# Row scores in two double banks, column scores in three single ones, small products in both rings

**Trace summary.** The page is one execution under the profiler, slowest core; times in us unless marked ns, Lnnn a source line. Parts: engine busy times, 40 slices in busy tenths (PEclk is TensorE's granted clock), DMA queues, the critical chain, the costliest instruction groups (busy, mean ns, idle before and its releaser), DMA issues. The chain is left out here.

```text
span 2512.8 us, 34220 instructions
## 1 busy us (share of the span) xinstructions
PE 2274.7 (91%) x11776; PEld 1093.3 (44%) x11776; DVE 1809.0 (72%) x3172; ACT 1721.5 (69%) x3107; POOL 401.3 (16%) x631
## 2 busy tenths in 40 slices
PE   2989898989999998989898989999897999999999
PEld 1333333333333333333333333333332788888887
DVE  1787878767784778687658767787871777777776
ACT  1377667657764676676547656766665888888887
POOL 3001010101101010101010101101001333333331
PEclk9999999989995899899869989999996999999999
DMA  7144251505333242516041505245110111111111
GB/s 142 14 58 62 40 88 28 87 25 79 53 50 57 46 61 42 72 34 95 18 60 41 87 16 87 41 61 70 37 35 27 53 62 61 52 45 55 61 48 45
DMA packets 63695, 137.64 MB, mean 55 GB/s; under 512 B 14880, under 2 KB 26272, under 8 KB 63392
## 3 DMA queue, kind: packets, MB, share of 16 engines
q1 hardware_dynamic: 60064, 133.90, 29.0%
q10 hardware_dynamic: 3456, 1.57, 0.4%
HBM read 57.31 MB, written 22.02 MB: 32 GB/s over the span
## 5 line engine op out<-in xcount | busy, mean ns | idle before, releaser
L463 DVE TENSOR_REDUCE h_half_nmax<-h_s_ps 128x1 f32<-128x512 f32 x2048 | 1287.8, 684 | 464.4 <-PE h_s_ps L705 451.5
L618 ACT ACTIVATE h_probs<-h_st_ps 128x512 f32<-128x512 f32 x2048 | 1086.4, 600 | 472.9 <-PE h_st_ps L842 468.5
L842 PE MATMUL h_st_ps<-h_qrep,h_krep 51*128 51x512 f32 x2048 | 699.7, 474 | 88.8 <-ACT h_probs L618 57.1
L705 PE MATMUL h_s_ps<-h_krep,h_qrep 48*128 48x512 f32 x2048 | 680.7, 495 | 106.9 <-DVE h_half_nmax L463 83.8
L705 PEld LDWEIGHTS h_s_ps<-h_krep,h_qrep 48*128 48x128 f32 x2048 | 281.4, 195 | 738.1 <-DVE h_half_nmax L463 633.1
L696 PE MATMUL h_pv<-h_probs,h_vT 128*32 128x512 f32 x4096 | 587.4, 648 | 0.0
L842 PEld LDWEIGHTS h_st_ps<-h_qrep,h_krep 51*128 51x128 f32 x2048 | 303.7, 195 | 321.7 <-ACT h_probs L618 202.6
L1364 PE MATMUL o_s<-o_k,o_q 128*128 128x512 f32 x768 | 224.5, 428 | 8.4 <-DVE o_q L1185 5.8
L1364 PE MATMUL o_pv<-o_pT,o_vT 128*128 128x512 f32 x768 | 208.1, 406 | 0.8 <-ACTq L1291 0.8
L1179 DVE TENSOR_TENSOR o_pT<-o_t,o_pT 128x512 fp32r<-128x512 f32 x256 | 164.5, 685 | 47.4 <-ACT o_pT L1316 44.9
L360 POOL TENSOR_SCALAR h_nparts<-h_nmax 128x16 bf16<-128x16 f32 x64 | 16.4, 256 | 1135.2 <-DVE h_nmax L471 1135.2
(11 more groups left out here) (108 smaller groups left out, 1255.5 us busy)
## 6 DMA issues: line engine op xcount, KB each, us to landing
h_krep<-h_kp SPq DMA_DIRECT2D x96, 256.0 KB, 9.3
h_qrep<-h_qp SPq DMA_DIRECT2D x192, 128.0 KB, 12.3
x_res<-out_dram SPq DMA_DIRECT2D x32, 512.0 KB, 3.4
num<-av SPq DMA_DIRECT2D x128, 64.0 KB
rrep<-rden_dram SPq DMA_DIRECT2D x16, 512.0 KB
out_dram<-o_y SPq DMA_DIRECT2D x16, 512.0 KB
h_x_in<-out_dram SPq DMA_DIRECT2D x15, 512.0 KB, 3.4
out_dram<-h_y SPq DMA_DIRECT2D x15, 512.0 KB, 2.7
```

The lines of the kernel that those rows point to most:

```text
L463: reduce = nc.vector.tensor_reduce(half_nmax[:, c, column:column + 1], s_ps[bank(n + r)][:, :], AX.X, ALU.max, negate=True)
L618: nc.scalar.activation(probs[g % 2][:, j, :], st_ps[bank(n)][:, :], ACT.Exp, scale=1.0 / CH ** 0.5).then_inc(exp_done, 1)
L705: nc.tensor.matmul(s_ps[bank(n)][:, :], qrep[par][rows, th, m, tile * P:(tile + 1) * P], krep[par][rows, m, c * HALF:(c + 1) * HALF], star ...
L842: nc.tensor.matmul(st_ps[bank(n)][:, :], krep[par][rows, quad * 2 + m, st * P:(st + 1) * P], qrep[par][rows, th, quad * 2 + m, :], start=T ...
```

**Old kernel.**

| | us |
|---|---|
| median of 3 runs | 2512.8 (2506.13 to 2544.38) |
| profiled execution, own time | 2514.53 |
| profiled execution, span | 2512.8 |
| TensorE matmul busy in the span | 2274.7 (91%) |
| VectorE | 1809.0 (72%) |
| ScalarE | 1721.5 (69%) |
| GpSimd | 401.3 (16%) |
| mean granted TensorE clock | 0.948 of full |

**Computes.**

```python
def _L0_conv_ref(x, gn_w, gn_b, qkv_w, qkv_b, proj_w, proj_b):   # 8 heads; _L1 is alike
    h = group_norm_32(x) * gn_w[:, None] + gn_b[:, None]
    qkv = jnp.einsum('oc,bct->bot', qkv_w, h) + qkv_b[:, None]
    ch = C // NUM_HEADS
    qkv = qkv.reshape(B * NUM_HEADS, 3 * ch, T)
    q, k, v = (qkv[:, :ch], qkv[:, ch:2 * ch], qkv[:, 2 * ch:])
    scale = 1.0 / jnp.sqrt(jnp.sqrt(jnp.asarray(ch, q.dtype)))
    w = jnp.einsum('bct,bcs->bts', q * scale, k * scale)
    w = jax.nn.softmax(w.astype(jnp.float32), axis=-1)
    a = jnp.einsum('bts,bcs->bct', w, v).reshape(B, C, T)
    return xr + jnp.einsum('oc,bct->bot', proj_w, a) + proj_b[:, None]
```

**Change tried.** Row scores go to two slots of two adjacent banks each: the two products of a pair (`r` = 0 and 1) fill one slot, are signalled once, and one VectorE operation takes both maxima, over 1024 columns in all. Column scores keep three single banks. The `misc` bank is gone. Small products read by ScalarE take a turn in the ring of column banks, those read by VectorE (average, values, output) a turn in the ring of row slots; values and output are then made and read for 1024 columns at a time. In TensorE's order both row pairs of a group now stand before the second two column products. Normalisation to `h` and the cast of keys and queries to their leading part go from ScalarE to GpSimd, one operation over 1024 columns each.

```diff
-    AVG, K0, K1, MAX1, Q0, Q1, V0, V1, MAX0, O0, O1 = 0, 3, 4, 5, 6, 7, 8, 11, 13, 14, 15
+    AVG, K0, K1, MAX1, Q0, Q1, V, MAX0, O = 0, 3, 4, 5, 6, 7, 8, 13, 14
+    FOR_ACT = (K0, K1, MAX1, Q0, Q1, MAX0)
-    BANKS = 3
+    COLUMN_BANKS = 3
+    ROW_SLOTS = 2
...
+    def places(last):
+        columns, rows = {}, {}
+        for s in range(4):
+            for k in range(GROUPS):
+                for j in range(QUAD):
+                    columns[s, k, j] = len(columns)
+                if (k in FOR_ACT if s % 2 == 0 else k in (MAX1, MAX0)) and not (last and s == 3 and k == MAX0):
+                    columns[s, k, "other"] = len(columns)
+                for c in range(2):
+                    if not (last and s == 3 and k + LEAD >= GROUPS):
+                        rows[s, k, c] = len(rows)
+                if s % 2 == 0 and k in (AVG, V, O):
+                    rows[s, k, "other"] = len(rows)
+        return columns, rows
...
-        s_ps = [psum(f"s_ps{i}", [P, HALF]) for i in range(BANKS)]
-        st_ps = [psum(f"st_ps{i}", [P, HALF]) for i in range(BANKS)]
+        s_ps = [psum(f"s_ps{i}", [P, 2, HALF]) for i in range(ROW_SLOTS)]
+        st_ps = [psum(f"st_ps{i}", [P, HALF]) for i in range(COLUMN_BANKS)]
         pv_ps = psum("pv", [P, HALF])
-        misc = psum("misc", [P, HALF])
...
     # GpSimd
+                nc.gpsimd.tensor_scalar(h[:, :], x_in[:, :], co[:, 2:3], co[:, 3:4], ALU.mult, ALU.add).then_inc(h_ready, 1)
...
             def split(n, which):
                 pool.wait_ge(evacuated, n)
-                split_parts(nc.gpsimd, own, which)
+                own.done(nc.gpsimd.tensor_copy(parts[which][:, 0, :], full[which][:, :]))
+                own.done(nc.gpsimd.tensor_tensor(parts[which][:, 1, :], full[which][:, :], parts[which][:, 0, :].bitcast(F32),
+                                                 ALU.subtract))
...
     # VectorE
-                for r in range(2):
-                    column = th * MH + r * MP + pair % MP
-                    dve.wait_ge(scores_ready, n + r + offset + 1)
-                    reduce = nc.vector.tensor_reduce(half_nmax[:, c, column:column + 1], s_ps[bank(n + r)][:, :],
-                                                     AX.X, ALU.max, negate=True)
+                dve.wait_ge(rows_ready, n)
+                reduce = nc.vector.tensor_reduce(half_nmax[:, c, th, :, pair % MP], s_ps[slot][:, :, :],
+                                                 AX.X, ALU.max, negate=True)
...
     # ScalarE
-            def leading(which, c):
-                cols = slice(c * HALF, (c + 1) * HALF)
-                own.mark(nc.scalar.copy(parts[which][:, 0, cols], full[which][:, cols]))
-
-            def normalise(c):
-                cols = slice(c * HALF, (c + 1) * HALF)
-                nc.scalar.activation(h[:, cols], x_in[:, cols], ACT.Identity, bias=co[:, 3:4],
-                                     scale=co[:, 2:3]).then_inc(h_ready, 1)
...
     # TensorE
+                for r in range(2):
+                    rows = slice(r * ROWS, r * ROWS + KS)
+                    product = nc.tensor.matmul(s_ps[slot][:, r, :], qrep[par][rows, th, m, tile * P:(tile + 1) * P],
+                                               krep[par][rows, m, c * HALF:(c + 1) * HALF], start=True, stop=True)
+                product.then_inc(rows_ready, 1)
...
                     for k in range(GROUPS):
                         if k % TILES == 0:
                             pe.wait_ge(mrow_dma, 32 * (2 * s + k // TILES + 1))
                         column_scores(k, 0)
                         scores_ahead(k, 0)
+                        scores_ahead(k, 1)
                         column_scores(k, 1)
                         if not (first and s == 0 and k == 0):
                             products(k - 1)
-                        scores_ahead(k, 1)
-                        in_shared_bank(k)
+                        if (s, k, "other") in columns:
+                            for_act(k)
+                        if (s, k, "other") in rows:
+                            for_dve(k)
```

More of the change, by code:

```diff
@@ L109, in many_heads, with freed @@
     LEAD = 12
-    AVG, K0, K1, MAX1, Q0, Q1, V0, V1, MAX0, O0, O1 = 0, 3, 4, 5, 6, 7, 8, 11, 13, 14, 15
+    AVG, K0, K1, MAX1, Q0, Q1, V, MAX0, O = 0, 3, 4, 5, 6, 7, 8, 13, 14
+    FOR_ACT = (K0, K1, MAX1, Q0, Q1, MAX0)
     STATS = 8
     PAIRS = 2 * B // 2
-    BANKS = 3
-    STEP = 2 * UNITS
+    COLUMN_BANKS = 3
+    ROW_SLOTS = 2
     CONSTS = 6
[L119 to L125, removed]
+    def places(last):
[12 more added lines that the diff above has]
+        return columns, rows
+    COLUMNS, ROWS_USED = (len(order) for order in places(False))
+    def freed(n):
+        same = [m for m in range(-COLUMN_BANKS, n) if (m if m >= 0 else m + COLUMNS) % COLUMN_BANKS == n % COLUMN_BANKS]
+        return same[-1] + 1 + COLUMN_BANKS
     ctx = ExitStack()
@@ L370, in _ @@
             pool.sem_inc(coef_ready, -1)
+            split(1, "k")
+            split(2, "q")
+            pool.sem_inc(evacuated, -2)
             split_max(1, 0)
@@ L457, in maximum, with output @@
-            def maximum(n, pair, c, offset=0):
-                th = pair // MP
-                for r in range(2):
-                    column = th * MH + r * MP + pair % MP
-                    dve.wait_ge(scores_ready, n + r + offset + 1)
-                    reduce = nc.vector.tensor_reduce(half_nmax[:, c, column:column + 1], s_ps[bank(n + r)][:, :],
-                                                     AX.X, ALU.max, negate=True)
[L465 to L472, removed]
+            def output(n, slot, nothing=False):
+                dve.wait_ge(rows_ready, n)
+                if nothing:
+                    own.done(nc.vector.tensor_copy(idle[:, :], s_ps[slot][:, 0, 0:2]))
+                else:
+                    own.done(nc.vector.scalar_tensor_tensor(
+                        out=y[:, :], in0=s_ps[slot][:, :, :].rearrange("p a t -> p (a t)"), scalar=wo[:, P:P + 1],
+                        in1=x_res[:, :], op0=ALU.add, op1=ALU.add))
+                dve.sem_inc(rows_done, 1)
+                dve.sem_inc(y_ready, 2)
@@ new lines, in maximum @@
+            def maximum(n, slot, pair, c):
+                th = pair // MP
+                dve.wait_ge(rows_ready, n)
+                reduce = nc.vector.tensor_reduce(half_nmax[:, c, th, :, pair % MP], s_ps[slot][:, :, :],
+                                                 AX.X, ALU.max, negate=True)
+                if pair % MP != MP - 1 or c == 0:
+                    reduce.then_inc(rows_done, 1)
+                else:
+                    own.done(reduce)
+                    dve.sem_inc(rows_done, 1)
+                    nc.vector.tensor_tensor(nmax[:, th * MH:(th + 1) * MH].rearrange("p (r m) -> p r m", r=2),
+                                            half_nmax[:, 0, th, :, :], half_nmax[:, 1, th, :, :],
+                                            ALU.min).then_inc(nmax_ready, 1)
@@ L476, in _ @@
                 statistics(part)
[L477 to L487, removed]
+            coefficients(1, 0)
+            own.done(values(2, 1, 0))
+            dve.sem_inc(rows_done, 1)
             dve.sem_inc(y_ready, 1)
-            dve.sem_inc(misc_for_dve, -3)
             for pair in range(LEAD):
                 for c in range(2):
-                    maximum(4 * (pair - LEAD) + 2 * c, pair, c, 4 * LEAD)
-            dve.sem_inc(scores_ready, -4 * LEAD)
+                    maximum(2 * pair + c + 3, c, pair, c)
+            dve.sem_inc(rows_ready, -(2 + 2 * LEAD))
             dve.wait_ge(g_in, 2)
@@ L500, in body @@
             def body(first=False, last=False):
+                _, order = places(last)
                 for s in range(4):
                     u = s // 2
-                    no_output = first and u == 0
                     for k in range(GROUPS):
[L505 to L519, removed]
+                        if s % 2 == 0 and k == 5:
+                            if first and u == 0:
+                                dve.sem_inc(den_ready, 1)
+                            else:
+                                invert(u + 1)
                         for c in range(2):
@@ L524, in body @@
                                 statistics(k - STATS)
[L525 to L530, removed]
+                            if (s, k, c) in order:
+                                n = order[s, k, c]
+                                maximum(n + 1, n % ROW_SLOTS, (k + LEAD) % GROUPS, c)
+                        if (s, k, "other") in order:
+                            n = order[s, k, "other"]
+                            if k == AVG:
+                                coefficients(n + 1, n % ROW_SLOTS, *((NEXT_EPS, True) if last and u == 1 else ()))
+                            elif k == V:
+                                values(n + 1, n % ROW_SLOTS, 1 - u, last and u == 1).then_inc(rows_done, 1)
+                            else:
```

(139 more changed lines are left out.)

228 lines of the change are left out of this document (71 added, 157 removed).

**Effect.** New time over old: 0.974, so faster.

The changed kernel took 2445.1 us, the median of four runs (2443.3 to 2451.5), against 2515.8 us before, now the median of four runs as well (2506.1 to 2544.4): a ratio of 0.974, 95% interval 0.970 to 0.977. It is faster, by 71 us; 113 us had been forecast.

The account below looks back on a forecast made before the run. The prediction took TensorE, working in order and held up by short waits on ScalarE and VectorE, as the bound. From 2513 us, less 154 for order, plus 35 given back, came 2394, stated as 2400 us, range 2310 to 2475.

Parts of the forecast that it names:

- The order of the row products: Many-headed stage, TensorE: second row pair (0.42 us) falls largely into the exponential wait; 0.3 us gained in 512 groups, 154 us.
- Start and end are even. Sum: 2513 - 154 + 35 = 2394: Whole kernel: no change at start and end; 154 us gained by order, 35 us given back; stated as 2400 us.
- ScalarE's casts and normalisation: Work moved from ScalarE to GpSimd, which at 31.66 busy of 300 us has room; no gain in us was given.
- The clock: Stretches at a lower granted clock are bound by TensorE's own work and gain less; hence 2400 us, not 2394.
- The maxima over 1024 columns: VectorE: about 1222 ns each against 2 x 684, not on the path; lets two slots suffice, two barely fit a group.
- 150 us less VectorE work: VectorE's maxima: 146 ns saved in each of 1024 wide maxima, off the path.
- Given back by shared slots: Values and output hold a row slot, about 0.9 us in 32 places, plus 0.4 us in 16 averages: 35 us.
- The strongest other side: Row pairs wait for full 1.22 us maxima, starving ScalarE: 0.15 us more in 512 groups, 2590 us; slower had chance 0.08.

**Why the prediction was right, and what it left out.**

The forecast was 2400 us with a range of 2310 to 2475; the kernel went from 2515.8 to 2445.1 us. The direction and the mechanism of the gain held: TensorE does the second row pair while it would wait for the first exponential. That the time fell into the range is in part luck. One consequence of the change was not seen, DMA issues that now stand ahead of ScalarE's exponentials; it cost some 165 us, and with these issues put back and all else as changed the kernel took 2280.3 us, below the range. Other gains that had not been forecast made up for more than half of it.

**The order of the row products: right.** The forecast said that the second row pair, put ahead of the third column product, falls into TensorE's wait for the first exponential, and took 0.3 us of its 0.42 us as gained in each of 512 groups. A plain group at full clock went from 2.94 to 2.67 us, 0.27 us, and TensorE's idle time in it from 0.3 us to 0.05 us or less. With the order alone put back plain groups returned to 2.91 us. Between two kernels without the flaw told below, the order is worth 142 us (2422.2 against 2280.3 us, on two chips; 120 us from the first to the last group of the two traces). The 154 us of the forecast were a little too much: at full clock 32 groups take 105.4 us in the old order and 97.6 us in the new, times 16 125 us.

**The step that failed, "Start and end are even. Sum: 2513 - 154 + 35 = 2394": the sum lacks a term, the DMA issue of the maximum rows.** The forecast listed what goes from ScalarE to GpSimd ("ScalarE's casts and normalisation"), but not that the two DMAs of the transposed maxima had moved on ScalarE: from behind the next group's first exponential to ahead of it. Issuing them takes 1.50 us of ScalarE's time in either place. In the new place the first exponential waits for it, the fourth column product waits for the exponential's bank, and TensorE stands still for 1.52 us; in the second step such a group lasts 4.16 us where it had been 3.00 us. Four groups of every 32 hold such a stop and are 1.3 to 1.5 us longer than with the issue put back. With this one placement put back and all else as changed the kernel took 2280.3 us instead of 2445.1 us. It is the main reason why the gain was 71 us and not some 220 to 235 us (2515.8 less 2280.3 is 235 us, but the two were not measured side by side; the ratio of 0.912 that was, gives 222 us).

In the trace an exponential whose input had been there for over a microsecond started only when both issues were over, after 1.71 us of idle time on ScalarE. The Trainium skill says of ScalarE's instruction queue that it is strictly first in, first out (TensorE: Matmul & The Clock Gate, section "Architectural detail: the array is 16× 32×32, not 1× 128×128"); the trace agrees with it.

**The clock: the wrong way.** The forecast allowed for stretches at the lower of the two levels (1.2 instead of 2.4 GHz) only as places that gain less. They grew: from 247 us in 6 stretches to 322 us in 49. Of the 48 that begin in this time, 47 begin in the group with such a stop or in the one behind it. The 165 us have two parts. With six throwaway matmuls in each stop ScalarE was as late as before and the groups as long (4.15 us), but TensorE did not stand still; the time at the lower clock fell to 99 us and the kernel took 2367.9 us. So some 77 us were the clock behind the stops, and the other 88 us (2367.9 less 2280.3) the stops themselves; between the profiled executions the parts are 83 and 73 us, and the groups' medians give 82 us for the stops (102.7 against 97.6 us for 32 groups, times 16). The filled kernel ran on another chip than the one with the issue put back. The Trainium skill (TensorE: Matmul & The Clock Gate, section "A second HAM failure mode: psum-queue depth-cycling") describes of another kernel short idle times between groups of matmuls that come often enough to make the clock alternate between its levels; the 49 stretches agree with it.

**The maxima over 1024 columns: half right.** The forecast put them off the path, and two maxima over 512 columns in their place gave 2455.8 us, 11 us more, with plain groups unchanged at 2.67 us. But it also said that the wide maximum lets two slots suffice. It is not needed for that: neighbouring narrow maxima overlap, 620 ns of busy time each. The same overlap makes the forecast's 150 us less VectorE work too large: it took two maxima at their durations of 684 ns, but 2048 of them were 1287.8 us of busy time, 629 ns each, and the wide ones are 1207.1 us, 81 us less.

**Given back by shared slots: mis-sized.** The forecast took, without a row for either figure, 0.9 us for each of 32 uses of a row slot by values or output, and 0.4 us for 16 averages, 35 us in all. From the traces, in the kernel with the late issue against the one before: values cost 2.8 us above plain groups against 2.5 us for the two halves before, output 2.4 against 2.9 us, the average 0.3 against 1.0 us. Together that is 5.5 against 6.4 us in each image-layer, so nothing was given back. These groups hold other changes too (work moved from ScalarE to GpSimd); no run has the slots alone changed.

**The strongest other side** (each row pair waits for a full maximum, 2590 us) did not come: a row pair waited about 0.2 us for its slot in a plain group, inside the wait for the exponential.

Together, at full clock: 32 groups took 108.3 us before and 102.7 us after; without the early issue it is 97.6 us. Times 16 that is 90 us gained, where 171 us were to be had.

What stays open is the cause of the rest of the gain: with order and issue both as before the kernel took 2422.2 us against 2515.8 us, a rest of some 94 us (on two chips) that the forecast did not have. The traces show where it lies, 100 us between the first and the last group. At full clock 32 groups take 105.4 instead of 108.3 us, times 16 46 us. At the end of a pass of the loop the passage fell from about 8.6 to 6.6 us, TensorE's standstill in it from 4.4 to 5.0 down to 3.3 to 3.6 us, and the stretch at the lower clock that goes with it from 24 or 72 us to 10 to 17 us; in all 119 instead of 247 us ran at the lower clock. How much of this belongs to the work taken from ScalarE, to the banks or to the shorter program was not run.

**What to carry to other kernels.**

When an engine that feeds a short ring of buffers also issues DMAs, ask what stands right behind the issue: put it behind the operation that gives a buffer back, not ahead of it. A diff that moves one call across another in the program order of an engine that is idle a third of the time can still cost more than its main idea gains; go through each engine's order, also where the diff only seems to merge helpers. And read the granted clock with the groups' lengths: it tells whether a stop costs only itself.

**What the runs showed of the hardware that I had not expected.**

- With stops of about 1.5 us, four in some 110 us, TensorE fell to its lower clock again and again: 322 us of 1772 at the lower level in 49 stretches; with the same stops filled by matmuls whose results nobody reads it was 99 us of 1692. Adding work made the kernel 77 us faster.
- The clock's answer was far from proportional. With the row pair behind the values the early issue left 680 us at the lower clock, with the row pair ahead 322 us. TensorE's stops were 1.76 us in the one and 1.53 us in the other, and plain groups had 0.28 us of idle time in the one and at most 0.05 us in the other; which of the two differences does it was not run. The same early issue cost 303 us in the one order and 165 us in the other.
- Two issues on ScalarE's queue took 1.50 us, more than two exponentials of 600 ns, and cost little where they stood behind the first exponential: 32 groups took 97.6 us with them and 96.9 us without, 11 us over the whole stage.
